# Cell sources spread two pieces ahead in two banks, and 23 cell blocks instead of 33 in the later mean passes

## The diff under test

- `spread_cells` writes to two banks in turn (the second was `bank[1]`), and is issued two pieces ahead of `fetch` instead of one. The bank that it takes had held the rank sums of the first pass and, in the later passes, every other edge term of a plain group: the rank sums go to free columns of `bank[0]`, and the edge terms have one bank in all passes.
- In the first pass `adjacency` and `keep` run two pieces behind instead of one, the rank matmul comes ahead of the block's first edge-term matmul and `place` also waits for that block's first pack, the plain group moves from piece 1 to piece 5, and its sums follow at piece 8 of the same block.
- In the later passes there are 23 blocks (92 groups binned) with six plain groups beside each, and one more at the end: 139 plain groups instead of 99.

```diff
-SAGE_BLOCKS, SAGE_GROUPS = 33, 3
+SAGE_BLOCKS, SAGE_GROUPS = 23, 6
...
-            ea_banks = [bank[0]] if first_pass else [bank[0], bank[1]]
-            at_plain = [1] if per == 1 else [1, 5, 9]
+            ea_banks = [bank[0]]
+            at_plain = [5] if first_pass else [1, 3, 5, 7, 9, 11]
+            at_sums = 8
...
+            add_at = 2
...
-            spread, adj_sum = bank[2], bank[4]
+            spread, adj_sum = [bank[2], bank[1]], bank[4]
...
-            rank_sum = bank[1][:, 0:TS]
+            rank_sum = bank[0][:, G * D:G * D + TS]
...
-                        wait(pe, (s_pays[s], 16 * lap + 16), (q["near_ready"], qn))
+                        wait(pe, (s_pays[s], 16 * lap + 16), (q["near_ready"], qn - 1))
                         for c in range(PC):
-                            last = nc.tensor.matmul(spread[:, c * SL:(c + 1) * SL], lo16[s][:, c, :].broadcast_to([SL, P]),
+                            last = nc.tensor.matmul(spread[(NPC * u + i) % 2][:, c * SL:(c + 1) * SL], lo16[s][:, c, :].broadcast_to([SL, P]),
...
-                             *([(q["pay_ready"], GB * (b + LEAD) + 1 if binned_ahead(b) else GB * B)] if first_pass else []))
+                             *([(q["pay_ready"], GB * (b + LEAD) + 2 if binned_ahead(b) else GB * B)] if first_pass else []))
...
                     def bin_event(b, u, r):
                         m = GB * b + r
+                        if r == 0:
+                            wait(pe, (q["pay_ready"], m), (q["bins_counted"], b + 1))
+                            nc.tensor.matmul(rank_sum, earlier16[:], in_bins[:], start=True, stop=True).then_inc(q["ranked"].handle, 1)
                         wait(pe, (s_attr_bin[r], 16 * (b + 1)), (q["pay_ready"], m),
-                             *([(q["rows_free"], b - LEAD + 1)] if r == 1 else []))
+                             *([(q["slot_ready"], b + 1)] if r == 1 else []), *([(q["rows_free"], b - LEAD + 1)] if r == 2 else []))
...
-                        if r == 0:
-                            wait(pe, (q["bins_counted"], b + 1), (q["slot_ready"], b))
-                            nc.tensor.matmul(rank_sum, earlier16[:], in_bins[:], start=True, stop=True).then_inc(q["ranked"].handle, 1)
...
-                            if not (isinstance(b, int) and qn == pieces - 1):
-                                spread_cells(qn + 1, *spot(b, u, it, i, 1))
+                            if not (isinstance(b, int) and qn + 2 >= pieces):
+                                spread_cells(qn + 2, *spot(b, u, it, i, 2))
...
+                            if first_pass and i == at_sums:
+                                plain_sums(b, u, it, 0)
                             begun = isinstance(b, int) and b == 0
-                            if first_pass and not (begun and i == 0):
-                                adjacency(*spot_before(b, u, it, i))
+                            if first_pass and not (begun and i < 2):
+                                adjacency(*two_before(b, u, it, i))
...
-                        nc.vector.tensor_scalar(near[k % R], spread[:, 0:PC * SL], part1[:], None, ALU.is_equal).then_inc(q["near_ready"].handle, 1)
+                        nc.vector.tensor_scalar(near[k % R], spread[k % 2][:, 0:PC * SL], part1[:], None, ALU.is_equal).then_inc(q["near_ready"].handle, 1)
...
-                        wait(ve, (q["ranked"], b + 1), *[(s_binned[r], 16 * G * (b - 1)) for r in range(GB)])
+                        wait(ve, (q["ranked"], b + 1), (q["pay_ready"], GB * b + 1), *[(s_binned[r], 16 * G * (b - 1)) for r in range(GB)])
...
+                            if first_pass and i == at_sums + 1:
+                                plain_accumulate(b, u, it, 0)
...
-                                if i:
-                                    keep(b, u, it, i - 1)
+                                if i > 1:
+                                    keep(b, u, it, i - 2)
```

More of the change, by code:

```diff
@@ L54 @@
 assert N * 2521 < 1 << 24 and all(n * 2521 >> 17 == n // TS for n in range(N))
-assert NG - GB * NBK == NBK + 1 and NG == (GB + SAGE_GROUPS) * SAGE_BLOCKS
+assert NG - GB * NBK == NBK + 1 and NG == (GB + SAGE_GROUPS) * SAGE_BLOCKS + 1
 assert NBK % UB and SAGE_BLOCKS % UB and RR == UB and RR % R == 0 and RR * (NG // RR) < NG
@@ L948, in plain_before, with two_before @@
                         return (b, u, it, j - 1) if j else (*after(b, u, it, -1), per - 1)
+                    def two_before(b, u, it, i):
+                        return (b, u, i - 2) if i > 1 else (*after(b, u, it, -1)[:2], NPC + i - 2)
                     def plain_event(b, u, it, j):
                         plain_ea(b, u, it, j)
-                        if not (isinstance(b, int) and b == 0 and j == 0):
+                        if not (first_pass or isinstance(b, int) and b == 0 and j == 0):
                             plain_sums(*plain_before(b, u, it, j))
@@ L1005, in _ @@
                     spread_cells(0, 0, 0, 0, 0)
+                    spread_cells(1, 0, 0, 0, 1)
                     over_blocks(body, B)(pe.Fori)
                     if first_pass:
+                        adjacency(B - 1, (B - 1) % UB, NPC - 2)
                         adjacency(B - 1, (B - 1) % UB, NPC - 1)
@@ L1070, in plain_event @@
                             plain_accumulate(b, u, it, j - 1)
-                        elif not (isinstance(b, int) and b == 0):
+                        elif not (first_pass or isinstance(b, int) and b == 0):
                             plain_accumulate(*after(b, u, it, -1), per - 1)
@@ L1126, in body @@
                             s, lap = laps(NPC, u, it, i, RR)
-                            if i == flush[0] + 2 and not (isinstance(b, int) and b == 0):
+                            if i == add_at and not (isinstance(b, int) and b == 0):
                                 add_block(*after(b, u, it, -1)[:2])
@@ L1227, in body @@
                                 weigh(qn, k, s)
-                                if i:
-                                    keep(b, u, it, i - 1)
+                                if i > 1:
+                                    keep(b, u, it, i - 2)
                                 elif not (isinstance(b, int) and b == 0):
-                                    keep(*after(b, u, it, -1), NPC - 1)
+                                    keep(*after(b, u, it, -1), NPC + i - 2)
                             if not (isinstance(b, int) and qn + RR >= pieces):
@@ L1245, in _ @@
                     if first_pass:
+                        keep(*after(*end, -1), NPC - 2)
                         keep(*after(*end, -1), NPC - 1)
```

## What the kernel has to compute

```python
def _sage_conv(x, src, dst, ea, Wl, bl, Wr):
    msg = jax.nn.relu(x[src] + ea)
    s = jax.ops.segment_sum(msg, dst, num_segments=N)
    cnt = jax.ops.segment_sum(jnp.ones((msg.shape[0],), msg.dtype), dst, num_segments=N)
    agg = s / jnp.maximum(cnt, 1.0)[:, None]
    return agg @ Wl + bl + x @ Wr

ea = edge_attr @ emb_ea                         # 16 attributes to 64 columns
x = relu(_sage_conv(x, src, dst, ea, Wl0, bl0, Wr0))
x = relu(_sage_conv(x, src, dst, ea, Wl1, bl1, Wr1))
x = _sage_conv(x, src, dst, ea, Wl2, bl2, Wr2)
```

## Baseline

| what | value |
|---|---|
| time, median of 3 runs | 14729.03 us (14726.67 to 14738.22) |
| profiled execution: its own time, its span | 14735.18 us, 14733.3 us |
| TensorE matmul busy over the span | 10876.3 us (74%) |
| VectorE, ScalarE, GpSimd busy | 8663.2 us (59%), 4472.5 us (30%), 8302.8 us (56%) |
| 200 to 3000 us (first pass): TensorE matmul, VectorE, GpSimd busy | 2246.34, 1682.43, 1339.75 us |
| 4000 to 4800 us (a later pass): TensorE matmul, VectorE, GpSimd busy | 698.16, 448.79, 376.64 us |
| mean granted TensorE clock, same two stretches | 0.77, 0.83 of full speed |

### One profiled run, no edit

The page is one execution under the profiler, slowest core; times in us unless marked ns, Lnnn a source line. Parts: engine busy times, 40 slices in busy tenths (PEclk is TensorE's granted clock), DMA queues, the critical chain, the costliest instruction groups (busy, mean ns, idle before and its releaser), DMA issues. The chain is left out here.

```text
span 14733.3 us, 291281 instructions
## 1 busy us (share of the span) xinstructions
PE 10876.3 (74%) x76483; PEld 9652.5 (66%) x76484; DVE 8663.2 (59%) x23645; ACT 4472.5 (30%) x9519; POOL 8302.8 (56%) x8516
## 2 busy tenths in 40 slices
PE   5887877787888888878887566666566666666665
PEld 4777777776777777768886455555555555555554
DVE  5656555566555555551114666667666667666666
ACT  2444333333111111110001333333333333333333
POOL 4444444442544354425351777774777774777774
PEclk9777777777888888879997555555555555555555
DMA  3444444442222222227673344332444332343332
GB/s 116 124 121 120 119 120 119 122 123 81 64 58 59 56 62 57 58 65 261 217 254 114 91 95 95 94 95 63 96 94 95 94 94 66 93 95 95 95 95 54
DMA packets 1180710, 1506.14 MB, mean 102 GB/s; under 512 B 379416, under 2 KB 906803, under 8 KB 1179290
## 3 DMA queue, kind: packets, MB, share of 16 engines
q10 hardware_dynamic: 367424, 691.34, 14.6%
q0 software_dynamic: 272384, 301.97, 11.7%
q1 hardware_dynamic: 539610, 498.60, 11.4%
HBM read 1212.18 MB, written 278.84 MB: 101 GB/s over the span
## 5 line engine op out<-in xcount | busy, mean ns | idle before, releaser
L1978 POOL DMA_INDIRECT rows<-gat_table,idx x2457 | 2359.8, 960 | 1309.3 <-issue 747.8
L1978 POOL DMA_INDIRECT Y<-gat_table,idx x2394 | 2308.6, 964 | 729.5 <-issue 729.5
L853 POOL DMA_INDIRECT bins<-scratch,slots x1288 | 1317.5, 1023 | 1714.5 <-DVE slots L1105 940.1
L865 POOL DMA_INDIRECT rows<-node_table,idx x1386 | 1351.8, 975 | 1567.7 <-DVE msg L1055 816.7
L1024 DVE TENSOR_SCALAR work<-scores,part 128x448 f32<-128x448 f32 x1456 | 989.7, 680 | 1678.4 <-PE scores L889 1661.9
L916 PE MATMUL bank<-xT 112*64 112x120 f32 (+1 forms) x11648 | 1677.2, 316 | 1.7 <-issue 1.7
L1192 ACT ACTIVATE xT<-xT 112x256 f32<-112x256 f32 x1456 | 605.4, 416 | 3368.6 <-DVE xT L1033 3052.9
L916 PEld LDWEIGHTS bank<-xT 112*64 112x64 f32 (+1 forms) x11648 | 1597.7, 171 | 26.8 <-issue 2.2
L1992 PE MATMUL scores<-ident,rep 128*128 128x128 f32 x2436 | 601.0, 424 | 1167.2 <-ACT rep L2083 964.9
L1992 PE MATMUL scores<-ident,scratch 128*128 128x128 f32 x2415 | 595.8, 424 | 1031.2 <-ACT scratch L2083 813.7
L2037 PE MATMUL bank<-sel,msg 128*72 128x32 f32 x9702 | 1308.6, 309 | 0.0
(11 more groups left out here) (249 smaller groups left out, 21483.1 us busy)
## 6 DMA issues: line engine op xcount, KB each, us to landing
work<-in_dst_rows SPq DMA_DIRECT2D x693, 448.0 KB
xT<-bins ACTq DMA_DIRECT2D x1456, 119.0 KB
adj<-work ACTq DMA_DIRECT2D x598, 240.0 KB
work<-adj ACTq DMA_DIRECT2D x184, 780.0 KB
xT<-adj ACTq DMA_DIRECT2D x184, 780.0 KB
bins<-zeros ACTq DMA_DIRECT2D x46, 1547.0 KB, 8.2
work<-in_attr SPq DMA_DIRECT2D x231, 224.0 KB
work<-in_dst_rows SPq DMA_DIRECT2D x693, 64.0 KB
```

The costliest lines, as they stand in the source:

```text
L853: nc.gpsimd.indirect_dma_start(bins, bass.IndirectOffsetOnAxis(slots[u % 2][:, r * G + j:r * G + j + 1], 0), binf[r][:, j, :], None).then_ ...
L865: nc.gpsimd.indirect_dma_start(rows[s][:, k, 0:D], None, table, bass.IndirectOffsetOnAxis(idx[s][:, k:k + 1], 0)).then_inc(s_rows[s].handl ...
L1978: nc.gpsimd.indirect_dma_start(rows[s][:, j, :], None, gat_table, bass.IndirectOffsetOnAxis(idx[s % RR][:, j:j + 1], 0)).then_inc(s_rows[s ...
```

## Forecast, written ahead of the run

The prediction took TensorE as the later passes' bound before the change and GpSimd after it. Savings of 250 us there and 110 us in the first pass gave 14729 - 250 - 110 = 14370 us, range 14230 to 14570 us.

## Timing with the edit

The kernel now needs 5.2% less time.

The changed kernel takes 13962.82 us (median of 4 runs, 13959.58 to 13977.07), the kernel before 14727.85 us beside it: a ratio of 0.9481, 95% interval 0.9465 to 0.9497. That is 765 us less, where 358 us were forecast (14370 us, from the 14728 us of before).

A forecast was written before the change was run, and what follows sets the result against it.

The forecast's parts named there:

- The later passes become bound by GpSimd's gathers: Later passes: GpSimd becomes the bound, 139 groups at about 9.1 us, 1290 against 1416 us a pass, 250 us saved in both.
- stalls on late rows: Later passes: 25 us a pass added to GpSimd's 1265 us for in-order stalls on rows that arrive late.
- Two spread banks take away TensorE's wait for VectorE in the later passes: Later passes: two banks and the earlier spread remove TensorE's 105.0 us wait for VectorE to read the single spread bank.
- The first pass: First pass: TensorE's largest wait, 212.7 us in stalls up to 8.0 us before fetch, stays, as fetch still waits for join.
- TensorE's three smaller waits in the first pass: First pass: waits of adjacency (101.1 and 29.1 us) and plain edge term (36.2 us), 290 us over the pass, 110 saved.
- The way to a slower end: Later passes: late rows stall TensorE, clock falls from 0.83 towards 0.5, kernel ends near 14900 us; chance of slower 0.07.

## Afterwards

### Why the prediction was right in its direction and wrong in size

The forecast was 14370 us with a range of 14230 to 14570 us, and 13962.82 us were measured, against 14727.85 us before. **The main cause of the measured gain** is in two places. In the first pass TensorE lost less time to a stall of 7.8 us a block and to its lower clock level (the granted clock rose from 0.77 to 0.87), which made 439 us: with the cell sources spread one piece ahead again in this pass, 262 of them went, and in the kernel before with only the plain group moved to piece 5, 172 us were won. In the two later passes 23 blocks with six gathered groups each gave work to GpSimd, which had been waiting, and took it from TensorE, which made 329 us. With only the later passes' mix of blocks and groups changed the kernel took 14401.56 us, and with all but that mix 14378.07 us, beside 14748.98 us for the kernel before.

*The later passes become bound by GpSimd's gathers: right.* Their pace was forecast as 9.1 us a group and is 9.0 (53.9 us for six). The 25 us a pass added for stalls on late rows did not come: GpSimd was hardly held up (1.2 us in 800), so late rows cost the other engines only slack. The term was mis-sized: 250 us forecast, 329 measured. 50 us of the difference are these stalls, and the pace of 9.0 instead of 9.1 us over 139 groups in each pass makes most of the rest.

*Two spread banks take away TensorE's wait for VectorE in the later passes: wrong.* With the whole change but 33 blocks and three groups, these passes took 3019.5 instead of 2938.2 us. Its sign held and its size did not: the wait was 94.0 us in 1000 instead of 105.0, in fewer and longer pieces, and the granted clock fell from 0.84 to 0.78. The sum did not suffer, as beside six groups GpSimd hides most of the cost: the mix alone gave 2591.2 us, the whole change 2609.6.

*The first pass: the step that failed.* It was put as: TensorE's stall of up to 8.0 us, once a block, ahead of the fetch of node rows "stays", because fetch still waits for VectorE's add (`join`), which stands behind the binning of a later block (`split`), and 110 us are saved from other waits. The pass became 439 us shorter, four times that. The dependence was read rightly, but not what stands ahead of the binning in VectorE's order. `near_cells`, VectorE's comparison, waited there for a spread of cell sources that TensorE issued only after summing five pieces. Spread earlier, the binning starts during those sums, and the stall is 4.9 us. Moving the binning ahead of `near_cells`, in the kernel before and with nothing else, cut the stall to 4.8 us and the pass by 161 us. With the spread put back to one piece ahead, the changed kernel's first pass was 262 us longer.

*TensorE's three smaller waits in the first pass sum to 290 us and 110 of them are saved: wrong in kind.* They were its waits for ScalarE's `keep`, for VectorE, and ahead of the plain group's edge term. The wait for keep was rightly expected to stay: 3.8 and 3.9 us a block. The wait for VectorE is 0.9 us a block against 1.1, and that of the plain edge term, 1.4 us a block, is gone, but with the plain group moved alone other waits grew by nearly as much. With `adjacency` and `keep` alone run two pieces behind, the kernel took 14768.12 us, against 14723.55 us for the kernel before beside it: that lag gains nothing by itself. No busy time was forecast to change, while of the 9.8 us won per block 6.0 is busy time and 3.8 idle. Moving only the plain group left idle time at 14.6 against 14.9 us a block, and cut busy time to 57.4 from 60.9. The work is nearly the same in each: TensorE's busy time per block times its granted clock is 60.9 x 0.77 = 46.9 us before, 57.4 x 0.81 = 46.5 with the plain group moved, 54.9 x 0.87 = 47.8 us changed. What changed is the level at which TensorE did it. With two levels, 1.2 and 2.4 GHz, a mean of 0.77 means 46% of the time at the lower one, 0.87 means 26%: an estimate of 35 and 17 us a block.

*The way to a slower end* was a lower clock in the later passes, with late rows stalling TensorE. The clock did fall there, from 0.84 to 0.74 (0.77 with the mix alone), but not to 0.5, and GpSimd remained the bound, with TensorE busy 89% of the time. So the fall was there, but it was small enough for GpSimd's pace to hide it.

*What stays open:* why moving the plain group (3.5 us of TensorE's work a block) lets TensorE return to 2.4 GHz sooner, while shortening the stall from 7.8 to 4.8 us alone hardly does (0.77 to 0.78). By the same estimate the time at the lower level is 35 us a block before, 32 with the shorter stall alone, 27 with the plain group moved alone and 17 with the whole change. The whole change, which shortens the stall and moves the plain group, gives 0.87, more than the two steps added. The plain group stood behind the stall with a wait of its own, 1.4 us on average, ahead of it, and nothing was run that keeps the work there without that wait.

### What to carry to other kernels

Before a stall is called fixed by a dependence, read what stands *ahead* of the long step in its engine's program and what that waits for: a long step behind a wait begins late, and the other engines' work that could cover it is then already spent. Where TensorE's granted clock is between its levels, put busy time times clock beside the period; if that product is the same in two variants, the difference in busy time between them is in the level, and a list of waits will miss it. When two bounds lie side by side, move work to the engine that waits before polishing the handshake: in the later passes here the mix gave 347 us and the second spread bank beside it nothing.

### What the runs showed of the hardware that was not expected

Moving 3.5 us of TensorE's work per block from right behind a stall to four and seven pieces later raised the granted clock over the whole stage from 0.77 to 0.81 and was worth 172 us with idle time nearly unchanged (14.6 against 14.9 us a block), while taking 3.4 us of idle time per block away left it at 0.78. Gathering waits into fewer and longer ones, 117 of 0.90 us into 68 of 1.38 us in 1000 us, by giving the second bank to the spread and leaving one to the edge terms, went with a fall from 0.84 to 0.78. And GpSimd's indirect DMAs kept their price in a stage in which GpSimd never rested and TensorE was busy 89% of the time: 979 ns busy and 0.30 us of issue each, against 971 ns and the same 0.30 us where GpSimd was idle for half the time.
